# The class of a pixel by an eight-largest and a search instruction per tile, in a centre-smoothing 1x1 convolution

**Profile.** The page is one execution under the profiler, slowest core; times in us unless marked ns, Lnnn a source line. Parts: engine busy times, 40 slices in busy tenths (PEclk is TensorE's granted clock), DMA queues, the critical chain, the costliest instruction groups (busy, mean ns, idle before and its releaser), DMA issues.

```text
span 4062.9 us, 93634 instructions
## 1 busy us (share of the span) xinstructions
PE 3889.2 (96%) x26630; PEld 3414.9 (84%) x26630; DVE 3780.7 (93%) x7226; ACT 3131.6 (77%) x7689; POOL 2519.9 (62%) x3097
## 2 busy tenths in 40 slices
PE   7789999999999999999999999999999999999967
PEld 6778888888888888888888888888888888888744
DVE  5589999999999999999999999999999999999865
ACT  3368788888888888888888888888888888888766
POOL 0066665666666576666666666576666657666676
PEclk8899999999999999999999999999999999999998
DMA  2256666666666666666666666676666666666544
GB/s 86 82 174 215 203 213 201 218 208 210 210 203 216 205 213 210 207 211 203 215 210 209 211 201 217 196 222 209 210 209 205 215 201 217 208 208 211 181 155 148
DMA packets 378262, 807.42 MB, mean 199 GB/s; under 512 B 49712, under 2 KB 50304, under 8 KB 378240
## 3 DMA queue, kind: packets, MB, share of 16 engines
q1 hardware_dynamic: 279168, 537.28, 41.6%
q0 software_dynamic: 99072, 269.88, 21.7%
HBM read 537.22 MB, written 269.75 MB: 199 GB/s over the span
## 4 chain that ended last, share of the span: by engine, by line
PE 52%; DVE 26%; issue 14%; POOL 3%; DMA 2%; DVEq 1%; ACT 1%; POOLq 0%; ACTq 0%; SPq 0%
PE conv_ps L464 12%; PE sim_ps L439 12%; PE yt_ps L430 7%; PE xt_ps L452 7%; PE conv_ps L469 6%; DVE blend L388 5%; DVE blend L345 5%; PE sum_bank L414 4%; PE sum_bank L416 4%; POOL blend L241 3%; DVE y_lo L352 3%; DVE tied L369 3%; DVE best_rank L373 3%; DVE best L367 2%; DVE rank L371 2%
## 5 line engine op out<-in xcount | busy, mean ns | idle before, releaser
L241 POOL DMA_INDIRECT blend<-centre_table,rows x2048 | 2118.9, 1035 | 894.6 <-issue 482.0
L439 PE MATMUL sim_ps<-class_t,stage 128*128 128x80 f32 x8192 | 988.7, 274 | 2.3 <-issue 1.5
L439 PEld LDWEIGHTS sim_ps<-class_t,stage 128*128 128x128 f32 x8192 | 965.6, 194 | 5.1 <-issue 4.5
L281 ACT ACTIVATE square<-blend 128x256 bf16<-128x256 f32 x2048 | 827.9, 405 | 121.5 <-DVE blend L345 93.4
L291 ACT ACTIVATE image<-xt_ps 128x1024 f32 (+1 forms) x512 | 525.8, 1027 | 459.8 <-PE xt_ps L452 459.6
L388 DVE SCALAR_TENSOR_TENSOR blend<-blend,alpha,image 128x256 f32<-128x256 f32 x2048 | 853.7, 479 | 27.3 <-ACT alpha L286 27.3
L464 PE MATMUL conv_ps<-y_hi,w_hi 128*128 128x512 f32 x2048 | 856.1, 418 | 7.6 <-ACT y_hi L276 7.5
L268 ACT ACTIVATE result<-conv_ps,bias 128x512 f32<-128x512 f32 x1024 | 648.1, 684 | 274.7 <-PE conv_ps L469 274.5
L464 PE MATMUL conv_ps<-y_hi,w_lo 128*128 128x512 f32 x2048 | 812.9, 397 | 0.0
L338 DVE TENSOR_TENSOR x_lo<-xt_ps,x_hi 128x1024 fp32r<-128x1024 f32 x512 | 623.4, 1218 | 83.0 <-ACT x_hi L295 83.0
L430 PEld LDWEIGHTS yt_ps<-ident,blend 128*128 128x128 f32 x4096 | 443.2, 141 | 303.9 <-DVE blend L388 226.7
(11 more groups left out here) (48 smaller groups left out, 3596.8 us busy)
## 6 DMA issues: line engine op xcount, KB each, us to landing
stage<-in_x_dram SPq DMA_DIRECT2D x512, 512.0 KB, 4.5
out_dram<-result SPq DMA_DIRECT2D x512, 512.0 KB
blend<-centre_table,rows POOLq DMA_INDIRECT x2048
centre_table<-centre POOLq DMA_DIRECT2D x16, 80.0 KB, 2.0
blend<-in_L_conv_fc_w_dram SPq DMA_DIRECT2D x1, 256.0 KB, 2.8
blend<-in_L_conv_centroids_dram SPq DMA_DIRECT2D x1, 80.0 KB, 1.9
bias<-in_L_conv_fc_b_dram SPq DMA_DIRECT2D x1, 1.0 KB, 2.6
```

Source lines behind the costliest of these rows:

```text
L241: pool.indirect_dma_start(blend[:, u, t, :], None, table, bass.IndirectOffsetOnAxis(rows[:, u, t:t + 1], 0)).then_inc(s_gather[u], 16)
L281: nc.scalar.activation(square[:, t], blend[:, (u + 2) % U, t], ACT.Square, accum_out=distance[:, u % 2, t:t + 1]).then_inc(s_dist, 1)
L439: last = nc.tensor.matmul(sim_ps[:, t, :], stage[:, u % 2, k, t * P:(t + 1) * P], class_t[:, k, :], start=(k == 0), stop=(k == KC - 1))
```

**Timings so far.**

| what | value |
|---|---|
| time, median of 3 | 4056.44 us (4053.61 to 4057.08) |
| profiled execution, its own time | 4064.73 us |
| its span in the trace | 4062.9 us |
| PE (TensorE matmul) busy | 3889.2 us, 96% |
| PEld (weight load) busy | 3414.9 us, 84% |
| DVE (VectorE) busy | 3780.7 us, 93% |
| ACT (ScalarE) busy | 3131.6 us, 77% |
| POOL (GpSimd) busy | 2519.9 us, 62% |
| chain that ended last | PE 52%, DVE 26%, issue 14%, POOL 3% |

**Task.**

```python
def _l2_normalize(x, axis):
    n = jnp.sqrt(jnp.sum(x * x, axis=axis, keepdims=True))
    return x / jnp.maximum(n, 1e-12)

def reference(features, centroids, fc_w, fc_b):   # (16,256,128,128), (80,256), (256,256,1,1), (256,)
    sim = jnp.einsum('bchw,nc->bnhw', _l2_normalize(features, axis=1), _l2_normalize(centroids, axis=1))
    idx = jnp.argmax(sim, axis=1)
    mask = jax.nn.one_hot(idx, 80, axis=1, dtype=features.dtype)
    sum_x = jnp.einsum('bnhw,bchw->bnc', mask, features)
    count = jnp.sum(mask, axis=(2, 3))[:, :, None]
    cent = sum_x / jnp.maximum(count, 1.0)
    delta = jnp.einsum('bnhw,bnc->bchw', mask, cent) - features
    alpha = jnp.exp(-jnp.mean(jnp.square(delta), axis=1, keepdims=True))
    x = features + alpha * delta
    out = jnp.einsum('bchw,oc->bohw', x, fc_w[:, :, 0, 0]) + fc_b[None, :, None, None]
    return jax.nn.relu(out)
```

**Patch.** Per tile of 128 pixels, `max` writes the eight largest of the 80 similarities and `max_index` the places at which these eight stand. The first place is the class. The mask is an equality of the class numbers 0 to 79 with it; `order` now counts up from 0. The index is no longer computed by VectorE: ScalarE copies it into the ring after x_hi, and x_lo of the next step waits for that copy. TensorE's similarities of the next block wait for the searches of this one, which read the PSUM tile that they overwrite. The setup's last ScalarE activation now raises the semaphore of x_hi by one, and the wait of x_lo counts one more.

```diff
--- before.py
+++ after.py
@@ -59,11 +59,9 @@
         x_hi = sb("x_hi", [P, T, CX], FP32R)
         x_lo = sb("x_lo", [P, T, C], FP32R)
         mask = sb("mask", [P, T, N], FP32R)
-        tied = sb("tied", [P, T, N], BF16)
-        rank = sb("rank", [P, T, N], BF16)
         order = sb("order", [P, T, N], BF16)
-        best = sb("best", [P, T])
-        best_rank = sb("best_rank", [P, T])
+        top = sb("top", [P, T, 8])
+        found = sb("found", [P, T, 8], U32)
         rows = sb("rows", [P, U, T], U32)
         blend = sb("blend", [P, U, T, C])
         square = sb("square", [P, T, C], BF16)
@@ -104,7 +102,8 @@
         s_rows = [sem(f"s_rows{n}") for n in range(2)]
         s_sim = sem("s_sim")
         s_xt = sem("s_xt")
-        s_best = sem("s_best")
+        s_top = sem("s_top")
+        s_found = sem("s_found")
         s_mask = sem("s_mask")
         s_index = sem("s_index")
         s_kept = sem("s_kept")
@@ -208,7 +207,7 @@
             pool.wait_ge(s_const, 1)
             nc.gpsimd.affine_select(out=ident[:, :], in_=ident[:, :], compare_op=ALU.not_equal, fill=1.0, base=0,
                                     pattern=[[-1, P]], channel_multiplier=1).then_inc(s_const, 1)
-            nc.gpsimd.iota(order_i, pattern=[[0, T], [-1, N]], base=N, channel_multiplier=0).then_inc(s_const, 1)
+            nc.gpsimd.iota(order_i, pattern=[[0, T], [1, N]], base=0, channel_multiplier=0).then_inc(s_const, 1)
             pool.wait_ge(s_const, 3)
             nc.gpsimd.tensor_copy(order[:, :, :].rearrange("p t n -> p (t n)"), order_i).then_inc(s_const, 1)
             nc.gpsimd.memset(x_hi[:, :, C:CX].bitcast(FP32), 1.0).then_inc(s_const, 1)
@@ -251,7 +250,8 @@
             nc.scalar.activation(cent_sq, cent_in, ACT.Square, accum_out=norm[:, 0:1]).then_inc(s_setup_act, 1)
             act.wait_ge(s_setup_act, 1)
             nc.scalar.activation(norm[:, 1:2], norm[:, 0:1], ACT.Sqrt).then_inc(s_setup_act, 1)
-            nc.scalar.activation(norm[:, 4:5], norm[:, 0:1], ACT.Exp, scale=-1.0)
+
+            nc.scalar.activation(norm[:, 4:5], norm[:, 0:1], ACT.Exp, scale=-1.0).then_inc(s_hi, 1)
             for k in range(KC):
                 act.wait_ge(s_setup_pe, k + 1)
                 nc.scalar.activation(w_hi[:, k, :], conv_ps[:, k, 0:O], ACT.Copy).then_inc(s_setup_act, 1)
@@ -293,6 +293,11 @@
                     if behind(b, j, u, 1):
                         act.wait_ge(s_sum, done(i - 1))
                     nc.scalar.activation(x_hi[:, :, 0:C], xt_ps[:, :, :], ACT.Copy).then_inc(s_hi, 1)
+                    act.wait_ge(s_found, done(i))
+                    if behind(b, j, u, RING):
+                        act.wait_ge(s_rows[1], done(i - RING))
+                    nc.scalar.activation(index[:, bass.ds(ring_group(b, j) * U + u, 1)].rearrange("p a t -> p (a t)"),
+                                         found[:, :, 0], ACT.Copy).then_inc(s_index, 1)
 
             schedule(act, step)
 
@@ -332,7 +337,8 @@
             def step(b, j, u):
                 i = nth(b, j, u)
                 if live(b, j, u, 1):
-                    dve.wait_ge(s_hi, done(i - 1))
+                    dve.wait_ge(s_hi, done(i))
+                    dve.wait_ge(s_index, done(i - 1))
                     if behind(b, j, u, 2):
                         dve.wait_ge(s_sum, done(i - 2))
                     nc.vector.tensor_tensor(x_lo[:, :, :], xt_ps[:, :, :], x_hi[:, :, 0:C].bitcast(FP32),
@@ -363,22 +369,20 @@
                         dve.wait_ge(s_table, landed(b - 2))
                     nc.vector.tensor_scalar(centre[:, :], sum_ps[:, 0:C], count[:, 1:2], None, ALU.mult).then_inc(s_centre, 1)
                 if live(b, j, u, 0):
+                    dve.wait_ge(s_const, 5)
                     dve.wait_ge(s_sim, done(i))
-                    nc.vector.reduce_max(best[:, :], sim_ps[:, :, :], AX_X).then_inc(s_best, 1)
-                    dve.wait_ge(s_best, done(i, 4) - 3)
-                    nc.vector.tensor_tensor(tied[:, :, :], sim_ps[:, :, :], per_class(best[:, :]), ALU.is_equal).then_inc(s_best, 1)
-                    dve.wait_ge(s_best, done(i, 4) - 2)
-                    nc.vector.tensor_tensor(rank[:, :, :], tied[:, :, :], order[:, :, :], ALU.mult).then_inc(s_best, 1)
-                    dve.wait_ge(s_best, done(i, 4) - 1)
-                    nc.vector.reduce_max(best_rank[:, :], rank[:, :, :], AX_X).then_inc(s_best, 1)
-                    dve.wait_ge(s_best, done(i, 4))
+                    for t in range(T):
+                        last = nc.vector.max(top[:, t, :], sim_ps[:, t, :])
+                    last.then_inc(s_top, 1)
+                    dve.wait_ge(s_const, 5)
+                    dve.wait_ge(s_top, done(i))
+                    for t in range(T):
+                        last = nc.vector.max_index(found[:, t, :], top[:, t, :], sim_ps[:, t, :])
+                    last.then_inc(s_found, 1)
+                    dve.wait_ge(s_found, done(i))
                     if behind(b, j, u, 1):
                         dve.wait_ge(s_sum, done(i - 1))
-                    nc.vector.tensor_tensor(mask[:, :, :], order[:, :, :], per_class(best_rank[:, :]), ALU.is_equal).then_inc(s_mask, 1)
-                    if behind(b, j, u, RING):
-                        dve.wait_ge(s_rows[1], done(i - RING))
-                    nc.vector.tensor_scalar(index[:, bass.ds(ring_group(b, j) * U + u, 1)].rearrange("p a t -> p (a t)"),
-                                            best_rank[:, :], -1.0, float(N), ALU.mult, ALU.add).then_inc(s_index, 1)
+                    nc.vector.tensor_tensor(mask[:, :, :], order[:, :, :], per_class(found[:, :, 0]), ALU.is_equal).then_inc(s_mask, 1)
                 if live(b, j, u, BLEND):
                     n = i - BLEND
                     slot = (u + 2) % U
@@ -433,7 +437,7 @@
                 if live(b, j, u, 0):
                     pe.wait_ge(s_load[u % 2], landed((b * GROUPS + j) * 2 + u // 2))
                     if behind(b, j, u, 1):
-                        pe.wait_ge(s_best, done(i - 1, 4) - 2)
+                        pe.wait_ge(s_found, done(i - 1))
                     for t in range(T):
                         for k in range(KC):
                             last = nc.tensor.matmul(sim_ps[:, t, :], stage[:, u % 2, k, t * P:(t + 1) * P], class_t[:, k, :],
```

**Outcome.** Change in run time: -1.7%.

The changed kernel took 3985.68 us (median of 4, 3980.81 to 3987.38), the one before 4055.38 us in the runs beside it. The ratio is 0.9826, with a 95% interval from 0.9809 to 0.9843, about 70 us less. The profiled execution after took 3984.23 us, its span is 3982.4 us. The profiled execution of before lies 9 us above its own median, so the two traces differ by 80.5 us, the medians by 70.

The account below looks back on a forecast made before the run. VectorE was taken to set the pace at 7.48 us a block; 1.8 us against 2.00 saves 0.2 us in each of 478 blocks, about 96 us, giving 3,960 us, between 3,870 and 4,130.

Parts of the forecast that it names:

- 0.16 us for each of eight: On VectorE, each of four eight-largest and four search instructions of 80 columns, after 0.08 us overlap; 1.3 us for eight.
- 0.5 us for two handoffs and the values to be loaded: On VectorE per block: 0.1 us for two handoffs, 0.4 us for the search taking in its eight values.
- The way to 4,340 us: Strongest way to slower: each search two instructions without overlap, 163 and 240 ns; 2.57 us, 0.6 us more a block.
- 96 us for 478 blocks: Blocks classified while others are blended: 1.8 us against 2.00 on VectorE, 0.2 us a block saved.
- a loop of 7.05 us: Ceiling on the gain, transposes to x_hi, index copy, next x_lo: at most 0.43 us less a block, 205 us in all.

**Why the prediction was right.**

It said 3,960 us between 3,870 and 4,130, and faster. The time came out at 3985.68 us, 25.7 us above, inside the range and on the right side. The gain is 1.7%, where the forecast meant 2.4%. If a change below 2% is called the same, this is the outcome to which it gave a chance of only 0.08, though the ratio's interval, 0.9809 to 0.9843, lies clear of 1.

**The main cause.** After the first image come 479 blocks in which, but for the first two, new pixels are classified while older ones are blended. They are called the blended stretch here. There VectorE set the pace with instructions back to back, at 7.45 us for the common (median) block. The change took 0.22 us of a block from it: 0.14 us because four MAX8 and four searches reach the mask after 1.78 us where maximum, tie test, rank and second maximum took 1.92 us, and 0.08 us because the index is no longer written there. The block fell to 7.26 us, and the stretch from 3605.1 to 3512.0 us. TensorE's weight loads for the back transposes waited 37.1 us for the last blend in 800 us before, and 10.8 us after. With the index copy alone put back on VectorE the common block was 7.32 us and the stretch 3545.8 us: 59 us of the gain are the classification's, 34 us the moved index's.

**The size of the new instructions was right.** The prediction took 0.16 us for each of eight and 0.5 us for two handoffs and the values to be loaded, 1.8 us; measured were 1.78 us. No row stood behind the 0.5 us, so that the sum came out to 0.02 us is in part luck. It had taken the search for one instruction with an addition. It is two, a load of 0.07 to 0.09 us and a search of 0.24 us, and one tile's pair starts 0.22 us after the last. The way to 4,340 us took 163 and 240 ns for them one behind the other. It did not come, because the load is short (0.077 us in the mean) and the two overlap. The Trainium skill, "Vector Engine (DVE) Microarchitecture Reference", section 3.9, says that the places are found in a separate pass of a value load and a search, and the trace agrees with its two instructions for each tile. The four MAX8 of 229 ns in 0.68 us start 0.15 us apart ((0.68 - 0.229) / 3). The same page of the Trainium skill gives in section 5.2 about 1.04 ns a column and 75 ns for each built-in instruction after overlap, an estimate of 158 ns for 80 columns, and the trace is near it.

**The term that was missing is the first image.** The sum counted 96 us for 478 blocks, and the traces show 93 us. It counted nothing for the first image, the first 32 blocks, in which nothing is blended yet. There VectorE is half idle and the block is a loop: transposes, the image copy and x_hi on ScalarE, x_lo on VectorE, the class sums and the next transposes on TensorE. The index copy was put into that loop, and x_lo was made to wait for it. The prediction saw this wait but used it only as a ceiling for the later stretch. It cost 13.3 us, 202.6 to 215.9 us. With two slots for the searches' result, so that x_lo no longer waits for the last copy, the first image took 203.4 us and the rest was unchanged. With the copy put back on VectorE it took 201.0 us.

The longer loop costs more than the copy. Of the first image's 32 blocks before, 12 took about 5.50 us and 20 about 6.83 us; after, 6 took about 5.64 us and 26 about 7.00 us. TensorE's granted clock went up and down between 2.4 and 1.2 GHz there, with a mean of 0.83 before and 0.81 after from 17 to 220 us, and of 0.84 with two slots. The short blocks had a granted clock of 1.00, the long ones, but for one, a mean of 0.65 to 0.77. The same wait, taken away, gave back both. No run tried them apart, but the traces give an estimate. x_lo starts 1.05 us after x_hi before and 1.20 us after it now, and 0.15 us for each of 32 blocks are 5 us. The other 8 us are six more blocks of the long kind, each about 1.35 us longer (7.00 - 5.64).

**The ceiling was misplaced.** The prediction named a loop of 7.05 us, from the start of the back transposes over x_hi and the index copy to x_lo. The ceiling lies higher, at some 7.25 us. With the second y_lo of each block cut to four columns, so that VectorE had about 0.5 us less to do, the kernel took 3986.39 us and the blended stretch 3511.5 us, as without the cut. VectorE then waited for TensorE's similarities, and TensorE's weight loads waited for the blend only 3 times in some 110 blocks. With the wait for the index copy taken away as well the common block was 7.24 us, so that loop is not what holds it. That TensorE's own sequence is the ceiling is read from these traces; no run made TensorE's work shorter. The change therefore brought VectorE just down to this pace. All of the 0.2 us still counted, but a larger saving on VectorE would have stopped there, and the prediction's ceiling would have been some 0.2 us a block too hopeful.

**The rest of the difference.** Of the 26 us by which the time lies above the forecast, 13 us are the first image and 3 us the blended stretch. The other 10 us lie in the runs: the traces differ by 80.5 us, and the median on which the forecast stood (4056.44 us) lies 70.8 us above that of after. The profiled execution of before alone was 8 us above that median.

**What to carry to other kernels.**

When an engine's work is shortened where it sets the pace, add up the next engine's steps start to start as well, and look for its waits in the weight loads too. Here TensorE stood 0.2 us behind, and half a microsecond more off VectorE won nothing. A small operation moved to an idle engine is free only in stretches in which no other instruction waits for it; go through the stretches of the kernel one by one, also the first one, in which half of the work is missing. When the wait exists only to protect a small buffer, a second slot takes it out of the loop.

**What the runs showed of the hardware.**

For 128x80 values in PSUM, a MAX8 takes 0.23 us and follows the last after 0.15 us. A search is a MATCH_VALUE_LOAD of 0.07 to 0.09 us and a FIND_INDEX8 of 0.24 us, and pairs follow each other after 0.22 us.

With three quarters of the gathers' indices on one row, the same 269.88 MB took 43.9% of the DMA engines' span and not 20.7%, and the kernel took 4151 us and not 3986 us with less work on VectorE. That the shared row is the reason is argued from this, and was not tested apart.
